# Byte offsets in the column lists, four-byte column copies, and five of 125 edge tiles fed by column copies instead of eight

## What was changed

The lists of source nodes are kept as byte offsets into a row of `nT`. On chip, once and beside the node stage, the lists are loaded over 128 partitions into the space of `hot_ring`, multiplied by four on DVE, and stored to two tables in DRAM; the short lists that the engines read come from those tables instead of from the inputs. A column is then copied as four `uint8` values at that byte offset, not as one `float32` at a node number, and six addresses instead of three are put into registers ahead of their copies. `SPECIAL` has five units of a round instead of eight, `COLBUF` five buffers instead of four; the tiles that leave `SPECIAL` get their rows by a gather. DVE and SP wait for the stored lists before the rounds begin.

```diff
@@ -3,7 +3,7 @@
-F32, I32 = mybir.dt.float32, mybir.dt.int32
+F32, I32, U8 = mybir.dt.float32, mybir.dt.int32, mybir.dt.uint8
@@ -28,13 +28,14 @@
 
-SPECIAL = [2, 5, 8, 11, 14, 17, 20, 23]
+SPECIAL = [4, 9, 14, 19, 23]
 COLS = dict(vector=53, scalar=75)
-COLBUF = 4
+COLBUF = 5
 LEADIN = 4
 LIST_AT = (21, 8)
-LOAD = 32
+LOAD = dict(vector=32, scalar=32)
+LISTED = 656
 STARTS = 5
@@ -77,12 +78,15 @@
     b_table = nc.dram_tensor("b_table", (N, H), F32, kind="Internal").ap()
+    byte_list = {who: nc.dram_tensor("bytes_for_" + who, (LISTED * LOAD[who],), I32, kind="Internal").ap() for who in COLS}
+    assert all(LISTED >= UNITS + LEADIN + ROUND and LISTED * LOAD[who] % P == 0 for who in COLS)
     agg = sb("agg", [P, NPAD], F32)
     nT, upper = shared[0:H, :], shared[H:P, :]
+    nT_bytes = nT.bitcast(U8)
     src = sb("src", [P, E // P], I32)
@@ -115,12 +119,13 @@
     win_from = upper[:, in_ring:in_ring + UNITS]
-    lists = {who: sb("columns_for_" + who, [1, LEADIN + ROUND, LOAD], I32) for who in COLS}
+    lists = {who: sb("columns_for_" + who, [1, LEADIN + ROUND, LOAD[who]], I32) for who in COLS}
     colbuf = sb("colbuf", [H, COLBUF, P], F32)
     hot_ring = sb("hot_ring", [P, HOTS, TILES, W], F32)
+    all_cols = hot_ring[:, :, :, :].rearrange("p s t w -> p (s t w)").bitcast(I32)[:, 0:sum(LISTED * LOAD[who] // P for who in COLS)]
     comb = sb("comb", [P, 2, UE], F32)
@@ -214,6 +219,9 @@
+    s_cols = sem("column_nodes_in")
+    s_byte = sem("column_bytes")
+    s_stl = sem("column_bytes_stored")
@@ -237,7 +245,7 @@
-    assert all(by(who, k + 1) - by(who, k) <= LOAD for who in COLS for k in range(ROUND))
+    assert all(by(who, k + 1) - by(who, k) <= LOAD[who] for who in COLS for k in range(ROUND))
@@ -294,6 +302,7 @@
         eng.dma_start(src[:, FIRST:], a["src"][:, FIRST:]).then_inc(s_src, 16)
+        store_column_bytes(eng)
 
@@ -340,6 +349,8 @@
                 eng.dma_start(dst[:, :], a["dst"]).then_inc(s_dst, 16)
+                for who, words in column_parts():
+                    eng.dma_start(words, a["cols_" + who]).then_inc(s_cols, 16)
         for to, of in later_loads:
@@ -430,6 +441,10 @@
 
+        def column_bytes():
+            eng.wait_ge(s_cols, 16 * len(COLS))
+            eng.tensor_scalar(all_cols, all_cols, 4, None, ALU.mult).then_inc(s_byte, 1)
+
         def window_spread():
@@ -495,7 +510,7 @@
         steps += [piece_end(1, ALU.min, n) for n in range(len(pieces))]
-        beside = {5: [late_fold], STARTS_AT - 1: [window_starts], STARTS_AT: [window_spread], STARTS_AT + 1: steps[0:2]}
+        beside = {5: [late_fold], STARTS_AT - 1: [window_starts], STARTS_AT: [window_spread], STARTS_AT + 1: steps[0:2] + [column_bytes]}
         for k in range(PAIRS):
@@ -566,21 +581,45 @@
 
-    def copied_columns(eng, who, copy, chunk):
+    def part_of(who, chunk, part, parts):
 
         first, last = by(who, chunk), by(who, chunk + 1)
-        _, nodes = nc.values_load_multi_w_load_instructions(
-            lists[who][:, chunk, 0:last - first], engines=[eng.engine], min_val=0, max_val=N - 1,
+        return first + (last - first) * part // parts, first + (last - first) * (part + 1) // parts
+
+    def loaded_columns(eng, who, chunk, part=0, parts=1):
+
+        first, last = part_of(who, chunk, part, parts)
+        at = first - by(who, chunk)
+        _, starts = nc.values_load_multi_w_load_instructions(
+            lists[who][:, chunk, at:at + last - first], engines=[eng.engine], min_val=0, max_val=4 * (N - 1),
             skip_runtime_bounds_check_because="an edge's source is a node")
-        of = [nT[:, ds(node, 1)] for node in nodes]
+        return starts
+
+    def copied_columns(eng, who, copy, chunk, starts, part=0, parts=1):
+
+        first, last = part_of(who, chunk, part, parts)
+        of = [nT_bytes[:, ds(start, 4)] for start in starts]
         for j in range(last - first):
-            if j % 3 == 0:
-                for ap in of[j:j + 3]:
+            if j % 6 == 0:
+                for ap in of[j:j + 6]:
                     eng.lower_ap(ap)
             at += COLS["vector"] if who == "scalar" else 0
-            end = copy(colbuf[:, special % COLBUF, at:at + 1], of[j])
+            end = copy(colbuf[:, special % COLBUF, at:at + 1].bitcast(U8), of[j])
         return end
+
+    def column_parts():
+
+        at = 0
+        for who in COLS:
+            words = LISTED * LOAD[who] // P
+            yield who, all_cols[:, at:at + words]
+            at += words
+
+    def store_column_bytes(eng):
+        eng.wait_ge(s_byte, 1)
+        for who, words in column_parts():
+            eng.dma_start(byte_list[who].rearrange("(p c) -> p c", p=P), words).then_inc(s_stl, 16)
 
@@ -648,10 +687,11 @@
             eng.dma_start(lists[who][:, at:at + n, :].rearrange("o k n -> o (k n)"),
-                          a["cols_" + who][ds(chunk * LOAD, n * LOAD)].unsqueeze(0)).then_inc(done, 16)
+                          byte_list[who][ds(chunk * LOAD[who], n * LOAD[who])].unsqueeze(0)).then_inc(done, 16)
 
 
+        eng.wait_ge(s_stl, 16 * len(COLS))
         load_list(eng, 0, 0, LEADIN, lead_in)
@@ -665,7 +705,8 @@
         for chunk in range(LEADIN):
-            copied_columns(eng, "vector", eng.tensor_copy, chunk).then_inc(col_ok["vector"], 1)
+            starts_v = loaded_columns(eng, "vector", chunk)
+            copied_columns(eng, "vector", eng.tensor_copy, chunk, starts_v).then_inc(col_ok["vector"], 1)
 
@@ -676,7 +717,8 @@
         for chunk in range(LEADIN):
-            copied_columns(eng, "scalar", eng.copy, chunk).then_inc(col_ok["scalar"], 1)
+            starts_a = loaded_columns(eng, "scalar", chunk)
+            copied_columns(eng, "scalar", eng.copy, chunk, starts_a).then_inc(col_ok["scalar"], 1)
 
@@ -766,7 +808,8 @@
                 wait_alone(eng, list_in[i // HALF_AT], 32 * r + 32)
-            copied_columns(eng, "scalar", eng.copy, i + LEADIN).then_inc(col_ok["scalar"], 1)
+            starts_a = loaded_columns(eng, "scalar", i + LEADIN)
+            copied_columns(eng, "scalar", eng.copy, i + LEADIN, starts_a).then_inc(col_ok["scalar"], 1)
             eng.wait_ge(pre_mm, r * ROUND + i + 1)
@@ -805,7 +848,8 @@
                 wait_alone(eng, list_in[i // HALF_AT], 32 * r + 32)
-            copied_columns(eng, "vector", eng.tensor_copy, i + LEADIN).then_inc(col_ok["vector"], 1)
+            starts_v = loaded_columns(eng, "vector", i + LEADIN)
+            copied_columns(eng, "vector", eng.tensor_copy, i + LEADIN, starts_v).then_inc(col_ok["vector"], 1)
             if i >= 1:
@@ -1057,10 +1102,10 @@
         at = [COLS[who] * len(SPECIAL) * k // ROUND for k in range(chunks + 1)]
-        listed = np.zeros((chunks + LEADIN + ROUND, LOAD), part.dtype)
+        listed = np.zeros((LISTED, LOAD[who]), part.dtype)
         for k in range(chunks):
             listed[k, 0:at[k + 1] - at[k]] = part[at[k]:at[k + 1]]
-        d["cols_" + who] = listed.reshape(-1)
+        d["cols_" + who] = listed.reshape(P, -1)
     return {k: np.ascontiguousarray(t) for k, t in d.items()}
```

## The program it belongs to

```python
def mlp2(h, W1, b1, W2, b2):
    return silu(h @ W1 + b1) @ W2 + b2

h_nodes = mlp2(x, node_W1, node_b1, node_W2, node_b2)            # 12500 x 64
h_edges = mlp2(edge_attr, edge_W1, edge_b1, edge_W2, edge_b2)    # 400000 x 64
msg_in = concatenate([h_nodes[dst], h_nodes[src], h_edges], -1)
msgs = mlp2(msg_in, msg_W1, msg_b1, msg_W2, msg_b2)
agg = segment_sum(msgs, dst) / maximum(counts, 1)[:, None]
upd = mlp2(concatenate([x, agg], -1), upd_W1, upd_b1, upd_W2, upd_b2)
out = layernorm_affine(x + upd, ln_g, ln_b)
return layernorm(x + out)
```

## Baseline

| | |
|---|---|
| time, median of 3 runs | 3761.03 us (3760.66 to 3764.04) |
| the profiled execution | 3784.75 us, span 3782.9 us |
| busy: PE, PEld | 2800.0 us (74%), 2194.2 us (58%) |
| busy: DVE, ACT | 2201.4 us (58%), 2362.1 us (62%) |
| busy: POOL | 2810.7 us (74%) |
| DMA | 352.17 MB, mean 93 GB/s |

### Profiler output for the unedited kernel

The page is one execution under the profiler, slowest core; times in us unless marked ns, Lnnn a source line. Parts: engine busy times, 40 slices in busy tenths (PEclk is TensorE's granted clock), DMA queues, the critical chain, the costliest instruction groups (busy, mean ns, idle before and its releaser), DMA issues.

```text
span 3782.9 us, 81262 instructions
## 1 busy us (share of the span) xinstructions
PE 2800.0 (74%) x16024; PEld 2194.2 (58%) x16024; DVE 2201.4 (58%) x14002; ACT 2362.1 (62%) x17035; POOL 2810.7 (74%) x2948
## 2 busy tenths in 40 slices
PE   5777777776777777777877677777777778777776
PEld 2656556555555665556666556555555566555664
DVE  4545646646656556556466466565565564665665
ACT  4766666666666665666666666666656666666664
POOL 4777777777777777777777777777777777777774
PEclk7876777877777777777677777777777776787776
DMA  7444444444444444444453444444444444444441
GB/s 214 90 91 97 89 83 94 88 97 92 91 97 91 90 89 86 94 97 88 83 102 80 96 92 91 97 89 90 89 86 94 97 86 84 93 90 98 92 91 43
DMA packets 259854, 352.17 MB, mean 93 GB/s; under 512 B 107224, under 2 KB 194119, under 8 KB 249486
## 3 DMA queue, kind: packets, MB, share of 16 engines
q1 hardware_dynamic: 163052, 245.71, 30.0%
q0 software_dynamic: 94624, 99.25, 14.2%
q10 hardware_dynamic: 1666, 1.95, 0.2%
HBM read 333.83 MB, written 12.82 MB: 92 GB/s over the span
## 4 chain that ended last, share of the span: by engine, by line
POOL 70%; issue 23%; DMA 3%; PE 3%; DVE 1%; SPq 0%; POOLq 0%; ACT 0%; DVEq 0%
POOL b_ring L717 70%; DMA b_ring<-b_table,src 3%; PE p_pre L622 1%; PE p_pre L616 1%; DMA work<-in_xT 1%; PE p_sum L631 0%; PE p_hid L726 0%; PE p_hid L355 0%; PE p_pre L367 0%; DMA b_table<-to_ab 0%; DVE to_ab L509 0%; PE p_sum L367 0%; DMA b_m<-in_msg_b 0%; PE p_last L842 0%; PE p_pre L625 0%
## 5 line engine op out<-in xcount | busy, mean ns | idle before, releaser
L717 POOL DMA_INDIRECT b_ring<-b_table,src x2925 | 2788.2, 953 | 894.8 <-issue 883.0
L582 ACT COPY colbuf<-shared 64x1 f32 x15096 | 1463.1, 187 | 172.1 <-issue 164.9
L622 PE MATMUL p_pre<-b_ring,ident 128*128 128x320 f32 (+1 forms) x1250 | 628.2, 594 | 790.8 <-DMA b_ring<-b_table,src 781.7
L616 PEld LDWEIGHTS p_pre<-wa_ring,comb 128*128 128x128 f32 x6250 | 1021.9, 244 | 251.8 <-issue 213.4
L616 PE MATMUL p_pre<-wa_ring,comb 128*128 128x64 f32 x6250 | 1028.5, 326 | 61.0 <-issue 47.5
L636 ACT ACTIVATE msg<-p_pre 128x320 f32<-128x320 f32 x625 | 273.8, 438 | 1119.6 <-PE p_pre L622 827.7
L798 DVE TENSOR_TENSOR agg<-agg,p_sum 65x64 f32 x625 | 136.1, 218 | 1349.7 <-PE p_sum L631 1228.7
L582 DVE COPY colbuf<-shared 64x1 f32 x10667 | 804.3, 138 | 126.9 <-issue 77.3
L631 PEld LDWEIGHTS p_sum<-hot_ring,msg 128*65 128x65 f32 x6250 | 598.5, 175 | 260.9 <-issue 151.1
L622 PEld LDWEIGHTS p_pre<-b_ring,ident 128*128 128x128 f32 x1250 | 257.0, 255 | 835.9 <-DMA b_ring<-b_table,src 832.8
L642 ACT ACTIVATE comb<-p_hid,b_e 64x320 f32<-64x320 f32 x1250 | 647.4, 518 | 63.2 <-PE p_hid L726 54.7
(11 more groups left out here) (105 smaller groups left out, 595.0 us busy)
## 6 DMA issues: line engine op xcount, KB each, us to landing
e_ring<-in_edgeT SPq DMA_DIRECT2D x250, 320.0 KB
shared<-in_dst_row SPq DMA_DIRECT2D x125, 640.0 KB
b_ring<-b_table,src POOLq DMA_INDIRECT x2925
e_ring<-in_edgeT SPq DMA_DIRECT2D x50, 400.0 KB
shared<-in_dst_row SPq DMA_DIRECT2D x25, 800.0 KB
wa_ring<-a_table SPq DMA_DIRECT2D x625, 16.0 KB
work<-in_xT SPq DMA_DIRECT2D x25, 250.0 KB
work<-in_x SPq DMA_DIRECT2D x25, 250.0 KB
```

The source lines that it names most:

```text
L582: end = copy(colbuf[:, special % COLBUF, at:at + 1], of[j])
L616: return eng.matmul(p_pre[:, i % 2, k * H:(k + 1) * H], comb[:, i % 2, k * P:(k + 1) * P], wa_ring[:, i % RING, :], start=k == 0, stop=False)
L622: last = eng.matmul(p_pre[:, i % 2, 0:n * H], ident[:, :], b_ring[:, slot, 0:n, :].rearrange("p k n -> p (k n)"), start=False, stop=n == T ...
L717: eng.indirect_dma_start(b_ring[:, b_slot(i), k, :], None, b_table, bass.IndirectOffsetOnAxis(ap=src[:, u * TILES + k:u * TILES + k + 1], ...
```

## A guess before measuring

The prediction took POOL, through the number and pace of its gathers, to bound the kernel. It summed 3761.0 + 94.3 for 75 more gathers + 0.5 for the start = 3856 us, range 3847 to 3864 us.

## Measured

New time over old: 1.0269, so slower.

The changed kernel takes 3863.16 us (median of 8 runs, 3861.31 to 3865.56) against 3762.16 us for the kernel before: +101.0 us, a ratio of 1.0269 with a 95% interval of 1.0258 to 1.0281.

What follows compares the result with a forecast made beforehand.

Steps and rivals of the forecast that it cites:

- Main cause: On POOL's path: three tiles return as 75 more gathers, 2925 to 3000, each at 1.258 us, +94.3 us.
- The relief of DVE and ACT buys nothing: On DVE and ACT: 9,600 of some 25,800 copies go, but neither engine is on the chain, so nothing is gained.
- the counter-case: At POOL's gathers: fewer column copies make each faster; 1.226 us pace gives 3761 us; no chance stated.
- The start hides the stored lists: At the first unit: multiplication, stores and wait delay it; up to about 15 us hidden, 0 to 2 us counted.
- a first wait of POOL near 114 us: At the start: POOL's first wait for PE comes 39 gathers after its first gather at 64.8 us.
- Whatever a four-byte copy is worth buys nothing either: In the column copies on DVE and ACT, off the chain: a four-byte copy or saved register step gains nothing.
- its margin: Around the whole time: 3847 to 3864 us, for a pace shifting by about 0.2% and a small start delay.
- The likeliest value: For the whole kernel: 3761.0 + 94.3 + 0.5 = 3856 us, with the tail unchanged.

## Review

### Why the prediction was right in the main and short by 7 us

**Main cause, right.** The change makes 75 more indirect gathers, 3000 instead of 2925, on a POOL engine that issues gathers one after the other from 65 us to the end and waits for nothing: no gap between two of them is over 0.32 us in any trace. With the tile count alone changed, from eight to five column tiles of 125, the kernel took 93.2 us more than before (ratio 1.0245), of the 101.0 us of the whole change. In that kernel's trace gathers start every 1.2517 us, and 75 x 1.2517 = 93.9 us. The forecast said 94.3 us for this term.

**The relief of DVE and ACT buys nothing, right.** The forecast counted nothing for some 9,600 copies fewer. With all column copies and their register loads left out of the kernel before, it took 3.8 us more, not less (ratio 1.0007, interval 0.9998 to 1.0017). So a faster DVE or ACT gives nothing back, and the counter-case, that fewer copies would speed up each gather, has no support: it wanted a period of 1.226 us, and no trace has one under 1.251 us.

**The start hides the stored lists, right as far as the traces show.** The forecast allowed 0 to 2 us for a later start, with 98.8 us for the first unit's sum and a first wait of POOL near 114 us. It had read the second unit: the first was done at 94.8 us, and at 90.5 us in the changed kernel, whose first gather came at 62.4 us instead of 64.8 us. What stands near 114 us isn't a wait either, but a gap of 0.30 us like all the others. Neither slip changes the sum.

**"Whatever a four-byte copy is worth buys nothing either": this step failed.** The range held the time, 3863.16 us, by 0.8 us only, and partly by luck, for its margin was meant for a pace that shifts and a small delay. The likeliest value, 3856 us, was the forecast of the tile count alone (3856.38 us measured). Missing was the other part: byte lists and byte copies by themselves, with eight column tiles, cost 7.8 us (ratio 1.0021, interval 1.0011 to 1.0031). The forecast took "not on the chain" for "no effect on the chain". One of DVE's steps, off the chain, reaches into POOL: the last normalisation of a node group, four operations of 125x128 float32 from SBUF to SBUF, 1.1 us once a round. A gather beside it takes up to 1.51 us instead of 0.946 us. Summed over each trace, that is 2.1 us in before, 1.6 us with the tile count alone, 7.8 us with bytes alone, and 6.3 us in the changed kernel. By these traces, one of each kernel, it accounts for 5.7 of the 7.8 us; the rest, within the noise of the times, stays open.

**How far that is shown.** The traces tie the long gathers to this step and its SBUF target. The same four operations with a PSUM target, in the first normalisation of each round, hold up no gather: the 40 beside it in the changed kernel take 0.944 to 0.948 us. And with the last one written to PSUM as well, none beside it is over 0.96 us. The times support this without proving it. With that edit the kernel with byte copies alone was level with before (-0.4 us, ratio 0.9994, interval 0.9984 to 1.0003), and the changed kernel was 92.3 us over before instead of 101.0. But these two ran on another chip, where before took 3770.0 us instead of 3763.16 us; neither of the two was timed there with its store to SBUF, and the absolute times fell by 1.3 and 0.8 us only. A rival, that byte copies slow every gather they run beside, doesn't fit: with bytes alone, gathers away from the step and beside five or more of DVE's copies took 0.9465 us on average and those beside none 0.9463 us, and the kernel before without any copies has the same long gathers, 5.7 us of them.

The Trainium skill, page "SBUF — State Buffer", section "Who interferes with whom", describes this as an exclusive lock: a `tensor_scalar` in a two-port mode and a GpSimd instruction share one port pair, and whichever issues second is fully blocked until the first is done. The traces agree in part: gathers that start just before or inside the step are the long ones, by up to 0.56 us, and with PSUM as the target they are not. They disagree on the order: gathers that started 0.26 to 0.28 us ahead of the step in the changed kernel took 1.49 to 1.51 us, while the step kept its 1.11 us. Whether these operations run in a two-port mode no run shows.

**Open.** Why the long gathers are common in one kernel and rare in another isn't known, and the moment at which a gather starts doesn't explain it. Of the gathers that started 0.04 to 0.28 us ahead of the step, all 8 in before took 0.946 to 0.961 us and all 11 with bytes alone took 1.33 to 1.49 us; at 0.52 us into the step one took 1.40 us in the changed kernel and one 0.96 us in before. Byte copies and no copies at all both bring them. The long ones that start inside the step last beyond its end, so the operations behind it may have a part. Nor does any run tell why the pace of a whole execution moves by half a per cent (1.258 us in the profiled one of before, 1.252 to 1.256 us in the others); it moves in the gather itself, with a median of 0.953 us in before and 0.945 us with bytes alone, while the gap stays at 0.305 us.

### What to carry to other kernels

Where one engine issues the same instruction from start to end with a fixed gap, the cost of a change is the count of those instructions times their period, and the busy time saved on other engines is worth nothing until it removes one of them: 232.6 us of DVE and 502.4 us of ACT copies went, 75 gathers came, and the kernel lost 101 us. When a kernel is bound by gathers issued from GpSimd, look also at the longest gather and at what DVE runs beside it; for a float32 `tensor_scalar` between two SBUF tiles another target is worth a test, timed against its own unedited kernel on the same chip. And before a period is taken from a profiled execution, compare that execution's time with the timed runs.

### What the runs showed of the hardware

- Copying a 64-partition column as four `uint8` values isn't cheaper than as one `float32`: DVE spent 85.8 ns busy per copy instead of 75.4 ns, ACT 101.8 ns instead of 96.9 ns.
- An indirect gather of 128 rows of 256 bytes holds POOL 0.944 to 0.953 us (medians of the eight traces) and starts 1.25 to 1.26 us after the last. DVE's column copies beside it make no difference: 0.9465 us on average beside five or more, 0.9463 us beside none, in the trace with byte copies and eight column tiles.
- The same gather took up to 1.51 us beside float32 operations of 125x128 on DVE from SBUF to SBUF, and 0.94 to 0.96 us in every round when they wrote to PSUM.
- Those DVE operations took 346 ns each in SBUF and 402 ns each with a PSUM target, in the changed kernel.
